# Reordering the last expert values of self attention behind its scores, and interleaving the steps of three gatings, in a decoder layer on 8 cores

## The chip, the cores and the metric

The kernel runs on the 8 cores of one Trainium2 chip. Each core runs the same program on its own data and none talks to another. Each core has five engines that run side by side and meet through semaphores: TensorE (PE; its weight loads are listed as PEld), VectorE (DVE), ScalarE (ACT), GpSimd (POOL) and SyncE (SP), which here only issues DMAs. The metric is the device time of the slowest core in microseconds (us).

## What is computed

A decoder layer of width 128 over two sequences of 512 tokens: a state-space mixer, a cross attention over 77 tokens, and a block of self attention and feed-forward, both of which mix 8 experts by a gating. A layer norm stands behind each. The change touches the gatings and the self attention:

```python
def _gating(flat_hs, sim, gates, min_experts):            # min_experts = 2
    logits = _normalize(flat_hs, -1) @ _normalize(sim, 0) - jax.nn.sigmoid(gates)
    gated = jax.nn.relu(logits)
    mask = (gated > 0).astype(gated.dtype)
    inactive = jnp.sum(mask, axis=1) == 0
    _, idx = jax.lax.top_k(logits, min_experts)
    onehot = jnp.sum(jax.nn.one_hot(idx, logits.shape[-1], dtype=gated.dtype), axis=1)
    mask = jnp.where(inactive[:, None] & (onehot > 0), 1.0, mask)
    return jax.nn.softmax(jnp.where(mask > 0, gated, -jnp.inf), axis=-1)

n1 = _layernorm(x, ln1_w, ln1_b)
rw = _gating(n1, smha_sim, smha_gates, 2)
q = jnp.einsum('btc,ech,bte->bth', n1, q_proj, rw)        # k and v in the same way
scores = jnp.einsum('bth,bsh->bts', q, k) * scale          # causal
attn = jnp.einsum('bts,bsh->bth', softmax(scores), v)
hs = x + jnp.einsum('bth,ehc,bte->btc', attn, o_proj, rw)
n2 = _layernorm(hs, ln2_w, ln2_b)
rw2 = _gating(n2, moe_sim, moe_gates, 2)
inter = gelu(jnp.einsum('btc,eci->btei', n2, w1))
out = hs + jnp.einsum('btei,eic,bte->btc', inter, w2, rw2)
```

## The kernel before

Four cores share a sequence. Each of them computes the mixer, the cross attention and the keys and values of self attention for all 512 tokens, and the rest (queries, scores, output, experts) for its own 128 tokens. Tokens are worked in two halves of 256 (`hf` 0 and 1). The order of the work on each engine is written out by hand, one program for each engine, and semaphores tie them together; on each engine instructions run in the order written.

**Keys and values.** The gating weights of a half are transposed on TensorE (`weights_t`, L726), copied by ScalarE (`weights_take`, L1500) and spread over the partitions, two experts at a time (`spread_weights`, L769). VectorE multiplies the normalised tokens by them (`weigh(g)`, L1248); TensorE then adds up keys (`keys(g)`, L782, four products of 256 columns) and values (`values(g)`, L792, eight passes of 128 columns). A pair of experts of a half is a number g: 0 to 3 are the first half, 4 to 7 the second. In the second half `keys_values(g)` runs for g = 4 to 7 (L855), with the products of the own queries (`own_queries`, L845) ahead of g = 7.

**Scores and softmax.** TensorE then waits for the queries (`aq_ready`) and the copy of the last keys (`kv_taken`), makes all scores with one f32 product of 512 columns, which the chip runs as two passes (L868), and adds the causal term through a bf16 product with the identity (L869). VectorE takes the maximum (L1288, L1289), ScalarE the exponential (L1546), TensorE transposes it (L874), ScalarE copies (L1548), and TensorE multiplies by the values (L879). `take_keys_values(1)` on ScalarE (L1525) copies keys (L1528) and values (L1530) of the second half ahead of the exponential.

**Fills.** Where TensorE would wait, `fill(name, bank)` (L399) lets it do products of 512 bf16 columns whose results nobody reads; `FILL` (L73) has their number for each place. There are six at "exp", between the scores and the transposes of the exponential.

**Gating.** VectorE works each gating in small operations: `gate_length` (L1175), `gate_ranks` (L1181) and `gate_weights` (L1200). `link` (L917) lets every one of them wait for its own end before the next operation starts. Three gatings run: m = 0 and 1 for the two halves of self attention (two blocks of 128 tokens), m = 2 for the experts of the own block. ScalarE gives the exponential of the logits for m = 0 and 1, POOL's power for m = 2 (L1690). In m = 1 POOL works at the same time on `x2_own_block` (L1637): a tensor_scalar (L1643) and a tensor_tensor (L1645) for each block after the first.

Of the kernel before, what the change touches and what calls it, by code (L numbers as in the profile page):

```python
# [19 lines left out]
ALU = mybir.AluOpType  # L20
ACT = mybir.ActivationFunctionType
AX_X = mybir.AxisListType.X
# [50 lines left out]
FILL = {"query0": 0, "S3": 0, "T3": 2, "V2": 0, "V3": 2, "parts0": 0, "norm0": 1, "norm1": 0, "weigh0": 2, "weigh1": 2, "exp": 6, "apT": 2, "weighted": 2, "norm2": 10, "n2T": 2, "gelu": 4}  # L73
# [32 lines left out]
def decoder_layer(nc, a, out):  # L106
    with ExitStack() as ctx:
        def sb(name, shape, dt=F32):
            return ctx.enter_context(nc.sbuf_tensor(name, shape, dt))
# [118 lines left out]
        g_idle, g_sum, g_total, g_rs = (sb("g_" + n, [P, KH]) for n in ("idle", "sum", "total", "rs"))  # L228
# [163 lines left out]
        def _(pe):  # L392
# [483 lines left out]
            fill("apT", Q_OWN)  # L876
            pe.wait_ge(s["apT_ready"], 1)
# [36 lines left out]
        def _(dve):  # L914
# [7 lines left out]


# [257 lines left out]
            def gate_ranks(m, blocks, at, router):  # L1181
# [5 lines left out]
                for k in range(blocks):  # L1187
# [6 lines left out]
                link(dve.tensor_tensor(shift, logit.unsqueeze(2).to_broadcast(square), logit.unsqueeze(3).to_broadcast(square),  # L1194
                                       ALU.subtract))
                link(dve.tensor_tensor(rank.rearrange("p k i j -> p k (i j)"), shift.rearrange("p k i j -> p k (i j)"),
                                       cst("tri").unsqueeze(1).to_broadcast([P, blocks, E * E]), ALU.is_gt))
                link(dve.tensor_reduce(cut(g_rank, blocks), rank, AX_X, ALU.add))

            def gate_weights(m, blocks, weights, parts=None):  # L1200

                dve.wait_ge(s["gexp_ready"], m + 1)
                link(dve.scalar_tensor_tensor(cut(g_open, blocks), cut(g_l, blocks), 0.0, cut(g_ex, blocks), ALU.is_gt, ALU.mult))
                link(dve.tensor_reduce(cut(g_sum, blocks), cut(g_open, blocks), AX_X, ALU.add))
                link(dve.tensor_scalar(cut(g_idle, blocks), cut(g_sum, blocks), 0.0, None, ALU.is_le))
                dve.scalar_tensor_tensor(cut(g_total, blocks), cut(g_idle, blocks), 2.0, cut(g_sum, blocks), ALU.mult, ALU.add)
                link(dve.scalar_tensor_tensor(cut(g_put, blocks), cut(g_rank, blocks), 1.5, wide(g_idle, blocks),
                                              ALU.is_lt, ALU.mult))
                dve.reciprocal(cut(g_rs, blocks), cut(g_total, blocks))
                link(dve.tensor_tensor(cut(g_w, blocks), cut(g_open, blocks), cut(g_put, blocks), ALU.add))  # L1210
                last = dve.tensor_tensor(weights, cut(g_w, blocks), wide(g_rs, blocks), ALU.mult)
                if parts is not None:
                    last = dve.tensor_tensor(parts[:, :, 0, :], cut(g_w, blocks), wide(g_rs, blocks), ALU.mult)
                link(last)
# [27 lines left out]
            gate_ranks(0, KH, NT, 0)  # L1242
            gate_weights(0, KH, g_rw[:, half_blocks(0)], rw_parts[:, half_blocks(0)])
# [21 lines left out]
            gate_ranks(1, KH, NT, 0)  # L1265
            gate_weights(1, KH, g_rw[:, half_blocks(1)], rw_parts[:, half_blocks(1)])
# [42 lines left out]
            gate_ranks(2, 1, LOGITS2, 1)  # L1309
            gate_weights(2, 1, rw_moe[:])  # L1310
# [19 lines left out]
        def _(act):  # L1330
# [194 lines left out]
            def take_keys_values(hf):  # L1525
                cols = slice(TH * hf, TH * (hf + 1))
                act.wait_ge(s["k_psum"], hf + 1)
                act.activation(akT[:, cols], ps[:, K_BANKS[hf], 0:TH], ACT.Copy).then_inc(s["kv_taken"], 1)  # L1528
                act.wait_ge(s["xe_used"], (E // 2) * (hf + 1))
# [5 lines left out]
            take_keys_values(0)  # L1535
# [204 lines left out]
```

## Time and profile before

| | us |
|---|---|
| median of 3 runs | 177.87 (177.57 to 177.94) |
| the profiled execution | 177.38 |
| its span on the slowest core (core 2) | 175.6 |
| spans of the other cores | 171.6 to 175.5 |
| PE busy on core 2 | 132.9 (76% of the span) |
| DVE busy | 121.9 (69%) |
| ACT busy | 73.8 (42%) |
| POOL busy | 67.3 (38%) |

The span runs from the first to the last instruction of a core. A busy share is an average over stages with different limits: the mixer, which fills the first 100 us, is bound by VectorE, and what follows is a chain through all engines. What a step is worth is therefore read from the chain that ended last and from the timeline around the step. PEclk is the share of TensorE's full clock that was granted in a stretch; 1.00 is 2.4 GHz.

### The profile page before, as it was taken

Reading aid. Unit: us, or ns where it says so; the run is one execution under the profiler, and the core shown is the slowest. Engines: PE = TensorE matmul, PEld = TensorE weight load, DVE = VectorE, ACT = ScalarE, POOL = GpSimd, SP = SyncE. Lnnn points to the kernel's source line nnn. Section 1 sums busy time; section 2 is a strip of 40 time slices with the busy share of each in tenths; the row PEclk is TensorE's granted clock in tenths of the full one; section 3 lists DMA queues with packets and bytes.
Section 4 is the critical chain, followed back from the end, with each engine's and each line's share of the span. In section 5 each row is a group of like instructions: output and inputs, shape, how many; then the busy total and the mean of one; then the engine's idle time right before and its main releaser. Section 6 shows DMA issues by size and latency. Waiting matters only on the chain.

```text
span 175.6 us, 2332 instructions; the slowest of 8 cores (171.6 to 175.6 us)
## 1 busy us (share of the span) xinstructions
PE 132.9 (76%) x802; PEld 84.9 (48%) x802; DVE 121.9 (69%) x219; ACT 73.8 (42%) x165; POOL 67.3 (38%) x65
## 2 busy tenths in 40 slices
PE   6769991899464966686577868778599899989950
PEld 6558770545131322452222535456277778846640
DVE  0257999939999999999999973967623755025373
ACT  0007789779654865453320273384102032250310
POOL 1034207996849555555755010061061800000321
PEclk9999999579999699999999999999858999999998
DMA  3899870000000000000000000000000000000000
GB/s 63 246 239 258 230 198 1 0 0 4 0 0 0 0 0 0 4 0 2 0 0 0 0 4 0 0 6 0 0 0 6 0 0 4 0 0 0 0 0 17
DMA packets 9518, 5.62 MB, mean 32 GB/s; under 512 B 840, under 2 KB 9173, under 8 KB 9506
## 3 DMA queue, kind: packets, MB, share of 16 engines
q1 hardware_dynamic: 9506, 5.47, 12.4%
q8 instruction: 6, 0.10, 0.2%
q14 instruction: 6, 0.05, 0.1%
HBM read 5.40 MB, written 0.07 MB: 31 GB/s over the span
## 4 chain that ended last, share of the span: by engine, by line
DVE 35%; PE 30%; issue 12%; ACT 10%; POOL 5%; DMA 4%; SPq 1%; DVEq 1%; POOLq 0%; ACTq 0%
DVE states L1041 13%; DVE ps L1015 7%; DMA x<-in_x 4%; PE ps L787 4%; PE ps L797 3%; PE ps L428 3%; ACT decay L1401 3%; PE ps L677 2%; PE ps L778 2%; PE ps L438 2%; PE ps L649 2%; POOL soft L1607 1%; DVE xs_max L1137 1%; PE ps L885 1%; PE ps L523 1%
## 5 line engine op out<-in xcount | busy, mean ns | idle before, releaser
L523 PE MATMUL ps<-prod,const 128*128 128x512 f32 x60 | 32.2, 663 | 3.3 <-POOL prod L1607 3.3
L1607 POOL TENSOR_TENSOR prod<-states,c_rep 128x1024 f32<-128x1024 f32 x10 | 23.7, 2371 | 16.4 <-DVE states L1041 14.7
L1041 DVE TENSOR_TENSOR_SCAN states<-decay,ps 128x1024 f32<-128x1024 f32 x11 | 25.2, 2286 | 4.0 <-ACT carry L1413 2.8
L1618 POOL TENSOR_TENSOR rstd<-var_eps,minus_half 128x2 f32<-128x2 f32 (+1 forms) x6 | 3.9, 654 | 54.4 <-DVE var_eps L1074 54.4
L1015 DVE TENSOR_TENSOR ps<-du,ps 128x1024 f32<-128x1024 f32 x16 | 19.6, 1227 | 1.0
L1401 ACT ACTIVATE decay<-delta,neg_a 128x255 f32<-128x255 f32 x44 | 18.6, 496 | 0.6 <-DVE delta L975 0.6
L523 PEld LDWEIGHTS ps<-prod,const 128*128 128x128 f32 x60 | 11.3, 204 | 14.3 <-issue 9.6
L497 PE MATMUL ps<-bc_parts,sel 96*128 96x256 bf16 x32 | 6.5, 288 | 13.9 <-DVE ps L1015 13.9
L1607 POOL TENSOR_TENSOR prod<-states,late 128x1024 f32<-128x1024 f32 x5 | 11.8, 2351 | 8.6 <-DVE states L1041 8.5
L497 PEld LDWEIGHTS ps<-bc_parts,sel 96*128 96x128 bf16 x32 | 2.6, 100 | 24.7 <-issue 24.4
L1041 DVE TENSOR_TENSOR_SCAN states<-late,ps 128x1024 f32<-128x1024 f32 x5 | 11.4, 2287 | 0.7 <-DVE ps L1023 0.6
L1420 ACT ACTIVATE c_rep<-ps 128x512 f32<-128x512 f32 x11 | 6.5, 594 | 10.3 <-PE ps L508 10.3
L403 PE MATMUL ps<-pick_bf,ident_bf 128*128 128x512 bf16 x35 | 9.8, 393 | 0.0
L1254 DVE TENSOR_TENSOR prod<-nT,ps 128x512 f32<-128x512 f32 x8 | 5.4, 685 | 6.1 <-PE ps L778 6.1
L787 PE MATMUL ps<-prod,w_k 128*128 128x256 f32 x32 | 9.5, 424 | 0.0
L797 PEld LDWEIGHTS ps<-w_v,prod 128*128 128x128 f32 x64 | 9.2, 209 | 0.5
L797 PE MATMUL ps<-w_v,prod 128*128 128x128 f32 x64 | 9.4, 294 | 0.0
L428 PE MATMUL ps<-xsT,conv_k 128*128 128x256 f32 x32 | 8.8, 430 | 0.0
L1401 ACT ACTIVATE late<-delta,neg_a 128x255 f32<-128x255 f32 x20 | 8.4, 497 | 0.0
L1464 ACT ACTIVATE xp<-xp 128x1232 f32<-128x1232 f32 x4 | 4.9, 1226 | 7.2 <-DVE xp L1148 7.2
L428 PEld LDWEIGHTS ps<-xsT,conv_k 128*128 128x128 f32 x32 | 6.9, 224 | 1.1
L1344 ACT ACT_TABLE_LOAD x1 | 1.3, 1283 | 14.1 <-PE ps L428 14.1
(241 smaller groups left out, 265.5 us busy)
## 6 DMA issues: line engine op xcount, KB each, us to landing
w<-in_L_ffn_w SPq DMA_DIRECT2D x2, 512.0 KB, 7.8
conv_k<-in_L_attn_conv_k SPq DMA_DIRECT2D x1, 512.0 KB, 5.4
w_k<-in_L_ffn_k_proj SPq DMA_DIRECT2D x1, 512.0 KB, 7.1
w_v<-in_L_ffn_v_proj SPq DMA_DIRECT2D x1, 512.0 KB, 8.8
w_q<-in_L_ffn_q_proj SPq DMA_DIRECT2D x1, 512.0 KB, 8.8
w_o<-in_L_ffn_o_proj SPq DMA_DIRECT2D x1, 512.0 KB, 7.7
const<-in_consts SPq DMA_DIRECT2D x1, 258.0 KB, 6.7
x<-in_x SPq DMA_DIRECT2D x2, 128.0 KB, 4.9
```

The source lines that it names most:

```text
L403: pe.matmul(bank(at), ident_bf[:], pick_bf[:].rearrange("p k t -> p (k t)"), start=True, stop=True)
L428: mm = pe.matmul(ps[:, conv_bank(hf, g), conv_col(hf, g):conv_col(hf, g) + TH], conv_k[:, t, P * g:P * g + P], xsT[:, g, TH * hf + t:TH * ...
L497: mm = pe.matmul(ps[:, u % 2, TH * i:TH * (i + 1)], sel32[:, 2 * m + i, :], bc_parts[:, hf, :], start=True, stop=True)
L523: mm = pe.matmul(bank(y_bank(hf)), ident, products_of[u][:, HV * i:HV * (i + 1), :], start=(m == 0 and i == 0), stop=(m == PAIRS - 1 and i ...
L787: mk = pe.matmul(ps[:, K_BANKS[hf], 0:TH], w_k[:, e, :], xe[:, g % 4, i, :], start=(e == 0), stop=(e == E - 1), skip_group_check=True)
L797: mv_ = pe.matmul(ps[:, V_BANKS[hf], P * k:P * (k + 1)], xe[:, g % 4, i, P * k:P * k + P], w_v[:, e, :], start=(e == 0 and k == 0), stop=( ...
L1015: dve.tensor_tensor(d_bu.rearrange("p (n h) t -> p n h t", n=2), du[:, hf].unsqueeze(1).to_broadcast([P, 2, HV, TH]), halves_of(u % 2).uns ...
L1041: dve.tensor_tensor_scan(states[:, u % 2].rearrange("p q t -> p (q t)"), decay[u % 3].rearrange("p q t -> p (q t)"), d_bu.rearrange("p q t ...
L1254: dve.tensor_tensor(xe[:, g % 4], nT[:, TH * hf:TH * (hf + 1)].unsqueeze(1).to_broadcast([P, 2, TH]), halves_of(spread_bank(g)), ALU.mult) ...
L1401: act.activation(decay[u % 3][:, q, 1:], delta[:, hf, h, 1:], ACT.Exp, scale=neg_a[:, h, n:n + 1]).then_inc(s["decay_ready"], 1)
L1420: act.activation(c_rep[u % 3].rearrange("p n t -> p (n t)"), bank(C_BANK), ACT.Copy).then_inc(s["crep_ready"], 1)
L1607: pool.tensor_tensor(products_of[u].rearrange("p (n h) t -> p n h t", n=2), states[:, u % 2].rearrange("p (n h) t -> p n h t", n=2), c_rep ...
```

## The change

On TensorE keys and values of the pairs 6 and 7 are taken apart: keys(6), the queries, keys(7), then the causal term as the first product of the scores' bank, the scores as two products of 256 columns (the first half waits for the first half's keys, the second for the copy of the second), and only then values(6) and values(7). The fills at "exp" go from 6 to 1. The wait for the copied values moves to the product that reads them.

On ScalarE the copy of the last values moves behind the exponential.

On VectorE `mark` counts an operation and `after` waits for one that was marked, so that independent steps of a gating can stand between. Whether a token has no open expert is now read from the greatest logit (`g_top`, a new operation in gate_ranks) and not from the sum of the open weights; the order of the steps in gate_weights changes.

```diff
-FILL = {... "exp": 6, ...}
+FILL = {... "exp": 1, ...}
...
-            for g in range(EP, 2 * EP):
-                if g == 2 * EP - 1:
-                    own_queries()
+            for g in range(EP, 2 * EP - 2):
                 keys_values(g)
-                if g + 2 < 2 * EP:
-                    spread_weights(g + 2)
+                spread_weights(g + 2)
                 if g == EP:
                     spread_own_weights()
+            keys(2 * EP - 2)
+            own_queries()
+            keys(2 * EP - 1)
+            pe.wait_ge(s["sel_ready"], 4)
+            pe.wait_ge(s["xe_ready"], 2 * EP)
+            pe.matmul(bank(A_SC), ident_bf[:], causal_bf[:], start=True, stop=True, skip_group_check=True)
             pe.wait_ge(s["aq_ready"], 1)
+            pe.wait_ge(s["kv_taken"], HALVES)
+            pe.matmul(ps[:, A_SC, 0:TH], aqT[:], akT[:, 0:TH], start=False, stop=True, skip_group_check=True)
             pe.wait_ge(s["kv_taken"], 2 * HALVES - 1)
-            pe.wait_ge(s["sel_ready"], 4)
-            pe.matmul(bank(A_SC), aqT[:], akT, start=True, stop=False)
-            pe.matmul(bank(A_SC), ident_bf[:], causal_bf[:], start=False, stop=True).then_inc(s["as_psum"], 1)
-            pe.wait_ge(s["kv_taken"], 2 * HALVES)
+            pe.matmul(ps[:, A_SC, TH:T], aqT[:], akT[:, TH:T], start=False, stop=True,
+                      skip_group_check=True).then_inc(s["as_psum"], 1)
+            values(2 * EP - 2)
+            values(2 * EP - 1)
             fill("exp", Q_OWN)
...
+            pe.wait_ge(s["kv_taken"], 2 * HALVES)
             pe.wait_ge(s["apT_ready"], 1)
...
+            def mark(ins):
+                chain[0] += 1
+                ins.then_inc(s["dve_chain"], 1)
+                return chain[0]
+            def after(count):
+                dve.wait_ge(s["dve_chain"], count)
...
             # gate_ranks, after the logits
-                link(shift)
-                link(compare)
-                link(rank)
+                shifted = mark(shift)
+                topped = mark(dve.tensor_reduce(cut(g_top, blocks), logit, AX_X, ALU.max))
+                after(shifted)
+                compared = mark(compare)
+                after(topped)
+                idle = mark(dve.tensor_scalar(cut(g_idle, blocks), cut(g_top, blocks), 0.0, None, ALU.is_le))
+                after(compared)
+                ranked = mark(rank)
+                return idle, ranked
             # gate_weights
-                link(open)
-                link(sum)
-                link(idle)
-                total
-                link(put)
-                reciprocal
-                link(sum of weights)
+                opened = mark(open)
+                after(idle)
+                after(ranked)
+                put = mark(put)
+                after(opened)
+                summed = mark(sum)
+                after(put)
+                both = mark(sum of weights)
+                after(summed)
+                link(total)
+                link(reciprocal)
+                after(both)
                 the product, and for m = 0 and 1 the same again as bf16, the remainders
...
             # ScalarE
-            take_keys_values(1)
+            take_keys(1)
             act.wait_ge(s["amax_ready"], 1)
             act.activation(ap_, bank(A_SC), ACT.Exp, ...).then_inc(s["aexp_done"], 1)
+            take_values(1)
```

In the diff of the gatings the operations stand by their names: shift is L1194, compare L1196, rank L1198, open L1203, sum L1204, idle L1205, total L1206, put L1207, reciprocal L1209, the sum of weights L1210, the product L1211 and L1213, the remainders L1216 to L1218.

## Rows read from the trace of the kernel before

**Rows 1.** Spans of the cores: span and mean granted clock of the slowest.
```profile
core 2: 175.6 us, clock 0.946
```
**Rows 2.** Windows, core 2: length, busy of five engines, granted clock, DMA, GB/s.
```profile
125.00:130.00 5.00, 3.80 (x12) 2.43 (x13) 3.24 (x12) 0.18 (x1) 2.44 (x4) 0.61 0.00 0
135.00:165.00 30.00, 27.52 (x182) 20.74 (x182) 12.53 (x39) 6.94 (x16) 5.11 (x9) 1.00 0.00 1
```
**Rows 3.** Chain that ended last, core 2: start, us of the chain, what.
```profile
128.12 1.71 PE ps L787 x4
...
147.12 1.06 PE ps L787 x4
...
150.86 0.86 PE ps L787 x4
151.72 0.89 PE ps L797 x8
152.61 0.86 PE ps L868 x2
153.47 0.23 PE ps L869
...
153.73 0.70 DVE a_max L1288
...
155.47 0.67 PE ps L874 x4
```
**Rows 4.** Timeline, core 2, around the scores: start, us, instruction, [idle before, releaser].
```profile
147.17 0.68 DVE L1254 TENSOR_TENSOR prod<-nT,ps 128x512 f32<-128x512 f32 x1
...
151.76 0.38 ACT L1528 ACTIVATE late<-ps 128x256 f32<-128x256 f32 x1 [0.59 <-PE ps L787]
...
155.47 0.66 PE L874 MATMUL ps<-const,late 128*128 128x128 f32 x4 [0.49 <-ACT late L1546]
```
**Rows 5.** Timeline, core 2, gating of the second half (m = 1).
```profile
136.53 0.29 DVE L1194 TENSOR_TENSOR g_gt<-g_l 128x128 f32<-128x128 f32 x1
...
136.73 0.60 POOL L1643 TENSOR_SCALAR x_part<-x,const 128x128 f32<-128x128 f32 x1
136.85 0.38 DVE L1196 TENSOR_TENSOR g_cmp<-g_gt,const 128x128 f32<-128x128 f32 x1
...
137.41 0.46 POOL L1645 TENSOR_TENSOR x_own<-x_own,x_part 128x128 f32<-128x128 f32 x1
...
137.59 0.31 DVE L1203 SCALAR_TENSOR_TENSOR g_open<-g_l,g_ex 128x16 f32<-128x16 f32 x1
...
138.38 0.16 DVE L1206 SCALAR_TENSOR_TENSOR g_total<-g_idle,g_sum 128x2 f32<-128x2 f32 x1
138.46 0.17 DVE L1207 SCALAR_TENSOR_TENSOR g_put<-g_rank,g_idle 128x16 f32<-128x16 f32 x1
...
138.65 0.45 POOL L1645 TENSOR_TENSOR x_own<-x_own,x_part 128x128 f32<-128x128 f32 x1
...
139.88 0.17 DVE L1218 TENSOR_TENSOR rw_parts<-g_r,rw_parts 128x16 bf16<-128x16 f32 x1
...
140.11 0.28 PE L731 MATMUL ps<-ident_bf,rw_parts 128*24 128x128 bf16 x2 [0.58 <-DVE rw_parts L1218]
```
**Rows 6.** Timeline, core 2, gating of the first half (m = 0).
```profile
121.49 0.17 DVE L1203 SCALAR_TENSOR_TENSOR g_open<-g_l,g_ex 128x16 f32<-128x16 f32 x1
...
123.37 0.17 DVE L1218 TENSOR_TENSOR rw_parts<-g_r,rw_parts 128x16 bf16<-128x16 f32 x1
...
124.49 0.28 PE L731 MATMUL ps<-ident_bf,rw_parts 128*24 128x128 bf16 x2
```
**Rows 7.** Timeline, core 2, gating of the experts (m = 2).
```profile
166.26 1.69 POOL L1690 TENSOR_TENSOR g_ex<-euler,g_l 128x8 f32<-128x8 f32 x1 [0.41 <-DVE g_l L1188]
...
167.39 1.95 PE L908 MATMUL ps<-w,late 128*128 128x128 f32 x16
168.06 0.17 DVE L1203 SCALAR_TENSOR_TENSOR g_open<-g_l,g_ex 128x8 f32<-128x8 f32 x1 [1.10 <-POOL g_ex L1690]
...
169.38 0.35 DVE L1321 SCALAR_TENSOR_TENSOR x3p<-ps,rw_moe,hx 128x128 f32<-128x128 f32 x1
```

More of the change, by code:

```diff
@@ L227, in decoder_layer @@
         g_cmp = sb("g_cmp", [P, KH, E, E])
-        g_idle, g_sum, g_total, g_rs = (sb("g_" + n, [P, KH]) for n in ("idle", "sum", "total", "rs"))
+        g_idle, g_sum, g_total, g_rs, g_top = (sb("g_" + n, [P, KH]) for n in ("idle", "sum", "total", "rs", "top"))
         g_rw = sb("g_rw", [P, K, E])
@@ L1193, in gate_ranks @@
                 square = [P, blocks, E, E]
[L1194 to L1198, printed above, removed]
@@ L1200, in gate_weights @@
-            def gate_weights(m, blocks, weights, parts=None):
-                dve.wait_ge(s["gexp_ready"], m + 1)
[L1203 to L1211, printed above, removed]
+                shifted = mark(dve.tensor_tensor(shift, logit.unsqueeze(2).to_broadcast(square),
+                                                 logit.unsqueeze(3).to_broadcast(square), ALU.subtract))
@@ new lines, in gate_ranks @@
+                topped = mark(dve.tensor_reduce(cut(g_top, blocks), logit, AX_X, ALU.max))
+                after(shifted)
+                compared = mark(dve.tensor_tensor(rank.rearrange("p k i j -> p k (i j)"), shift.rearrange("p k i j -> p k (i j)"),
+                                                  cst("tri").unsqueeze(1).to_broadcast([P, blocks, E * E]), ALU.is_gt))
+                after(topped)
+                idle = mark(dve.tensor_scalar(cut(g_idle, blocks), cut(g_top, blocks), 0.0, None, ALU.is_le))
@@ new lines, in gate_ranks, with gate_weights @@
+                after(compared)
+                ranked = mark(dve.tensor_reduce(cut(g_rank, blocks), rank, AX_X, ALU.add))
+                return idle, ranked
+            def gate_weights(m, blocks, idle, ranked, weights, parts=None):
+                dve.wait_ge(s["gexp_ready"], m + 1)
+                opened = mark(dve.scalar_tensor_tensor(cut(g_open, blocks), cut(g_l, blocks), 0.0, cut(g_ex, blocks), ALU.is_gt, ALU.mult))
+                after(idle)
+                after(ranked)
+                put = mark(dve.scalar_tensor_tensor(cut(g_put, blocks), cut(g_rank, blocks), 1.5, wide(g_idle, blocks),
+                                                    ALU.is_lt, ALU.mult))
+                after(opened)
+                summed = mark(dve.tensor_reduce(cut(g_sum, blocks), cut(g_open, blocks), AX_X, ALU.add))
+                after(put)
+                both = mark(dve.tensor_tensor(cut(g_w, blocks), cut(g_open, blocks), cut(g_put, blocks), ALU.add))
+                after(summed)
+                link(dve.scalar_tensor_tensor(cut(g_total, blocks), cut(g_idle, blocks), 2.0, cut(g_sum, blocks), ALU.mult, ALU.add))
+                link(dve.reciprocal(cut(g_rs, blocks), cut(g_total, blocks)))
+                after(both)
+                weighted = mark(dve.tensor_tensor(weights, cut(g_w, blocks), wide(g_rs, blocks), ALU.mult))
@@ L1212, in gate_weights @@
                 if parts is not None:
-                    last = dve.tensor_tensor(parts[:, :, 0, :], cut(g_w, blocks), wide(g_rs, blocks), ALU.mult)
-                link(last)
+                    weighted = mark(dve.tensor_tensor(parts[:, :, 0, :], cut(g_w, blocks), wide(g_rs, blocks), ALU.mult))
+                after(weighted)
                 if parts is not None:
@@ L1241, in _ @@
             x_finish(2)
-            gate_ranks(0, KH, NT, 0)
-            gate_weights(0, KH, g_rw[:, half_blocks(0)], rw_parts[:, half_blocks(0)])
+            idle, ranked = gate_ranks(0, KH, NT, 0)
+            gate_weights(0, KH, idle, ranked, g_rw[:, half_blocks(0)], rw_parts[:, half_blocks(0)])
             EP = E // 2
@@ L1308, in _ @@
             gate_length(2, 1, LOGITS2)
-            gate_ranks(2, 1, LOGITS2, 1)
-            gate_weights(2, 1, rw_moe[:])
+            idle, ranked = gate_ranks(2, 1, LOGITS2, 1)
+            gate_weights(2, 1, idle, ranked, rw_moe[:])
             dve.wait_ge(s["hx_ready"], 1)
```

13 lines of the change are left out of this document (8 added, 5 removed).

## Prediction, made before the changed kernel had run

> **What bounds the kernel now.** I read the spans of the cores first, then the chain that ended last, then the timeline around each place that the change touches, then the granted clock by stretch. The slowest core, core 2, spans 175.6 us [rows 1]; its execution took 177.38 us, so 1.8 us lie around the span. The median of the three runs is 177.87 us, 0.49 us above this execution; I make the sum on the trace and subtract it from both.
>
> From 135 us to the end the chain is one serial path. It goes through the gating of the second half on VectorE, a transpose and the spreads, then without a break through TensorE (keys and values of pairs 4 to 7, queries, scores), then through the softmax, the rest of the attention, the second gating of the experts and the sums. The granted clock is 1.00 there, against 0.61 in the stretch from 125 us [rows 2]. So a microsecond taken out of the chain after 135 us should be taken off the end, as long as nothing else steps in. Three places matter.
>
> **Scores and the last values.** On the chain the two last pairs cost 0.86 us for keys and 0.89 for values each; then come the two passes of the scores, 0.86, and the causal term, 0.23 [rows 3]. Scores are complete at 153.70. VectorE's maximum begins at 153.73, and after it and the exponential the transposes begin at 155.47: 1.76 us in which TensorE does its six fills and then stands idle for 0.49 [rows 3, 4].
>
> The change takes values(6) and values(7) out from ahead of the scores: 2 x 0.89 = 1.78 us earlier, so scores end at 153.70 - 1.78 = 151.92. The causal product only changes its place, and two halves of the scores have the same columns as one whole. The exponential's answer would then be there at 151.92 + 1.76 = 153.68. But values now stand between: TensorE needs 1.78 for them and one fill. Six fills end at 155.47 - 0.49 = 154.98, so one is (154.98 - 153.70) / 6 = 0.21. TensorE is free at 151.92 + 1.78 + 0.21 = 153.91, which is 0.23 after the exponential. TensorE's own work is thus the new bound of this stage, and the transposes begin at 153.91 instead of 155.47: **1.56 us**. The same from the other side: idle 0.49 and five fills of 0.21 go.
>
> What could spoil it: the second half of the scores waits for ScalarE's copy of the last keys. That copy begins 0.04 after keys end and takes 0.38 [rows 3, 4]. It was behind values(7); now causal and the first half cover it, 0.23 + 0.43 = 0.66 us, which leaves 0.24 for the wait to be seen. Without that cover it would cost up to 0.24. The queries come 0.89 earlier and keys(7) too, but what they need from VectorE is all done by 147.17 + 0.68 = 147.85 [rows 4], while queries would start behind keys(6), at 147.12 + 1.06 = 148.18 [rows 3], and reach their second four experts some 0.9 later. ScalarE's copy of the last values moves behind the exponential: 0.38 us from 153.7, done near 154.1, before the transposes' result at 153.91 + 0.67 = 154.58, so it hides. Values are then needed only for the product after that. No moved step issues a DMA, and SP's and POOL's queues stay as they are. Bounds: 1.3 (the copy's slack gone) to 1.79 (transposes when the exponential ends).
>
> **Gating of the first half.** Its last step ends at 123.37 + 0.17 = 123.54, and TensorE, still in the values of the cross attention, comes to the transpose at 124.49 [rows 6]. 0.95 us of cover: worth nothing, and one operation more costs nothing.
>
> **Gating of the second half.** This one is on the chain: TensorE waits 0.58 us for its last step [rows 5]; that is also the most that can be gained here. Operations with a wait between them start 0.20 apart when small (0.17 + 0.03). Without a wait the next starts 0.08 after: total and put, 138.38 and 138.46 [rows 5]. In the old order the open weights wait for the rank, and behind them come, each waiting for the one before, their sum, the idle flag, total with put, the reciprocal with the sum of weights, and the product twice. In the new one the idle flag comes from a maximum of the logits that runs in the shadow of the compare, and the open weights wait for no rank and start behind its reading, 0.84 after the shift's start instead of 0.96. What then counts is open, sum, total, reciprocal, product, 0.20 apart. Undisturbed, as in gating 0, the first remainder would start 1.93 after the shift instead of 2.43: 0.50 less, with one operation more.
>
> But POOL works here at the same time, on its own block: a tensor_scalar (L1643) and a tensor_tensor (L1645), three pairs, one each 1.24 us. Operations of VectorE that meet them are longer: the compare 0.38 where the shift of the same shape takes 0.29, the open weights 0.31 where gating 0 has 0.17 [rows 5, 6]. Put as a start held back, they began 0.21 after the start of L1643 and 0.32 after that of L1645. With these holds the new order runs (from the shift's start at 136.53): compare ends at 0.70, rank at 1.02, open is held to 1.21 as before and ends near 1.37; sum 1.40; the sum of weights wants 1.48 and is held to 1.64 by the second L1643, and total stands behind it till 1.72; reciprocal 1.91; product 2.11. The second L1645 starts at 2.12 [rows 5]. If the product goes first and the next is held, the last step ends at about 3.28; if the product is held, at 3.45; in the kernel before at 140.05 - 136.53 = 3.52. With nothing held after open, at 3.03. So 0.07, 0.24 or 0.49; I take the middle, **0.2 us**. The price of a hold is known only from these few rows; I keep -0.5 to 0.5.
>
> The Trainium skill (SBUF — State Buffer, Who interferes with whom) says that VectorE with two inputs in SBUF and a GpSimd instruction that reads SBUF exclude each other, and that the later one stands for the whole instruction. That they hinder each other the rows agree with. The length differs: the compare ended at 137.23, before the L1643 that it met did at 136.73 + 0.60 = 137.33 [rows 5]. By the rule taken literally this gating would lose 0.5 us instead of gaining 0.2.
>
> **Gating of the experts.** POOL's power ends at 167.95; open starts at 168.06 and the first weighted sum at 169.38 [rows 7], 1.32 us. Ranks and the new idle flag lie under the power. Afterwards the old order has seven starts in a row that count (open, sum 0.20, idle 0.20, total 0.20, put 0.08, reciprocal 0.20, sum of weights 0.08, product 0.20) plus 0.20 to the sums; the new one has open, sum, total, reciprocal, product: 4 x 0.195 = 0.78 to the product, 0.98 to the sums. POOL is idle. **0.33 us**, bounds 0.15 (two more waits in front of put) to 0.35. The experts' products (L908) run from 167.39 on for 1.95 and end at 169.34 [rows 7]; the sums reach their second four only at the fifth, after the start of the first by more than a microsecond, so they don't wait.
>
> The Trainium skill (VectorE: DVE Perf Modes, The DRAIN you can't avoid) says that leaving out semaphores between operations gains nothing, since the next waits for the pipeline to empty. Total and put, 0.08 apart with 0.16 of length, show otherwise here [rows 5]. By that rule only the count of operations would matter: one fewer here, some 0.2, and one more in the gating before.
>
> **Sum.** 1.56 + 0.2 + 0.33 = 2.1 us. On the profiled execution 177.38 - 2.1 = 175.3; on the median 177.87 - 2.1 = **175.8 us**. The bounds of the parts add to 1.3 - 0.5 + 0.15 = 0.95 and 1.79 + 0.5 + 0.35 = 2.64: 176.9 and 175.2; on the lower side I add 0.3 for the spread of the runs, 0.37 us.
>
> **Rivals.**
> 1. POOL takes gating 1's gain and more: an operation held for POOL's whole reported length. Then the sum of weights waits to 2.03, the product to 2.57, the first remainder to 3.29 and the last step ends near 4.0, 0.5 late: 1.56 + 0.33 - 0.5 = 1.4, so 176.5 us. For it: the open weights ended just as POOL did. Against: the compare. 0.13.
> 2. The change does not do what it says: queries or keys(7), now earlier, meet a wait as long as the time won, so that scores come when they came; only the gatings give 0.5: 177.3 us. Against: done by 147.85, needed from 148.18 on. 0.06, half of it within 0.2%.
> 3. Slower: TensorE's clock falls to 1.2 GHz in the stretch after 140 us. At 128.12 four keys products took 1.71 instead of 0.86 us [rows 3] at a granted clock of 0.61 [rows 2]. Six microseconds at the low level cost about 3.0; 177.87 - 2.1 + 3.0 = 178.8 us. It decides from 4.2 us at the low level on. For it: six bf16 fills give way to one. Against: 1.00 in the stretch with fills and idle [rows 2], and the change leaves TensorE with less idle time, not more. 0.05.
>
> **Chances.** Forecast 0.76, rivals 0.13, 0.06, 0.05. The range 174.9 to 176.9 holds forecast and rival 1. A measurement of this kernel can tell about 0.2% from no change. Faster: 0.76 + 0.13 + 0.03 = 0.92; within: 0.03; slower: 0.05.
>
> **What would show it.** Right: scores complete about 1.8 us sooner after the queries' operands, TensorE without idle from keys(4) to the transposes, the transposes directly behind the fill and some 0.2 after the exponential; open of the experts' gating to the first sum 1.0 instead of 1.32. From the shift of gating 1 to its last step 3.3 instead of 3.52, and VectorE's long operations again at L1645. Wrong: idle time of TensorE ahead of the second half of the scores or of keys(7); a gating 1 as long as before; a granted clock under 1.00 after 140 us.

## The result, and the profile after

The changed kernel takes 176.03 us (median of 6 runs, 174.96 to 176.12); the kernel before took 177.83 in 6 runs of the same comparison. The ratio is 0.9888, with a 95% interval of 0.987 to 0.9905: 1.1% faster, 1.80 us, and 1.7 to 2.3 us by the interval; 175.8 against 177.87 had been forecast, 2.1 us or 1.2%. In a second comparison (e10 below) the ratio was 0.9875 (0.9847 to 0.9904).

The page and the cores of the profiled execution (176.04 us):

```profile
span 174.3 us, 2327 instructions; the slowest of 8 cores (170.0 to 174.3 us)
PE 129.5 (74%) x793; PEld 83.9 (48%) x799; DVE 121.8 (70%) x222; ACT 73.8 (42%) x165; POOL 68.2 (39%) x65
```

But for TensorE's (132.9 to 129.5 us), busy times have hardly moved; what went is time on the chain. The spans of single cores are a poor ruler for it. In the kernel before, the gating of the second half begins at 132.51 us on core 4 and at 136.53 on core 2; the granted clock from 125 to 130 us was 1.00 on core 4 and 0.61 on core 2 [rows 2]. So I measure from the shift of that gating (g_gt, 128x128) to the end of the instruction with which SyncE issues the last store, on each core, and call it the **tail**. The stored data land 1.20 to 1.25 us later in every kernel here. The kernel before has 37.44 to 37.47 us on all eight cores. The changed kernel has 35.19 or 35.20 on four cores and 35.36 or 35.37 on four: 2.27 or 2.10 us less. The granted clock of the tail is 1.00 here as before; the window of after that answers to [rows 2], same columns:

```profile
135.00:165.00 30.00, 27.88 (x193) 22.49 (x196) 13.32 (x43) 7.20 (x17) 5.66 (x10) 1.00 0.00 1
```

The chain that ended last, changed kernel, core 2 (answers to [rows 3]):

```profile
147.66 1.06 PE ps L787 x4
148.72 1.78 PE ps L848 x16
150.50 0.87 PE ps L787 x4
151.37 0.05 issue
151.42 0.59 PE ps L870 x2
152.01 0.53 PE ps L872 x2
152.54 1.78 PE ps L797 x16
154.32 0.22 PE ps L403
154.54 0.46 PE ps L879 x4
```

Keys of pair 6, queries, keys of pair 7, two halves of scores (the causal product lies under the first row of L870), both values, one fill, the transposes: the chain stays on TensorE, and neither the maximum nor the exponential stands on it any more. It is not free of waits, though. TensorE loads the weights of a product ahead of it (rows PEld), and twice this load waits. The timeline of the same stretch (answers to [rows 4]):

```profile
151.40 0.38 ACT L1554 ACTIVATE late<-ps 128x256 f32<-128x256 f32 x1 [0.59 <-PE ps L787]
151.42 0.59 PE L870 MATMUL ps<-late,aqT 128*128 128x256 f32 x2
151.84 0.30 PEld L872 LDWEIGHTS ps<-late,aqT 128*128 128x128 f32 x2 [0.23 <-ACT late L1554]
151.85 0.69 PE L872 MATMUL ps<-late,aqT 128*128 128x256 f32 x2
...
152.58 0.69 DVE L1314 TENSOR_REDUCE a_max<-ps 128x1 f32<-128x512 f32 x1 [4.19 <-PE ps L872]
...
154.08 0.19 ACT L1576 ACTIVATION_READ_ACCUMULATOR late<-ps,a_nmax 128x1 f32 x1
154.16 0.38 PE L403 MATMUL ps<-pick_bf,ident_bf 128*128 128x512 bf16 x1
...
154.32 0.42 PEld L879 LDWEIGHTS ps<-const,late 128*128 128x128 f32 x4 [0.17 <-ACT late L1576]
154.36 0.38 ACT L1559 ACTIVATE late<-ps 128x256 f32<-128x256 f32 x1
154.38 0.60 PE L879 MATMUL ps<-const,late 128*128 128x128 f32 x4
...
155.02 0.60 ACT L1579 ACTIVATE late<-ps 128x512 f32<-128x512 f32 x1 [0.28 <-PE ps L879]
...
155.76 1.13 PE L885 MATMUL ps<-late 128*128 128x128 f32 x8 [0.35 <-ACT late L1579]
```

The second half of the scores (L872) waits for the copy of the last keys (L1554, done at 151.79): its two passes take 0.69 where the same two of the first half take 0.59. On every core its second pass starts 0.31 after its first, where passes without a wait start 0.22 apart, so the wait costs 0.09.

The exponential ends at 154.27 and the transposes begin 0.11 later. Their weight load has waited 0.17 for the exponential, and the copy of their result begins 0.75 after the exponential's end (155.02), as in the kernel before. So the fill and the exponential end together here. The copy of the last values (L1559) is done at 154.74, before ScalarE is wanted again at 155.02.

The gating of the second half (answers to [rows 5]):

```profile
137.29 0.29 DVE L1209 TENSOR_TENSOR g_gt<-g_l 128x128 f32<-128x128 f32 x1
...
137.62 0.37 DVE L1213 TENSOR_TENSOR g_cmp<-g_gt,const 128x128 f32<-128x128 f32 x1
...
138.17 0.45 POOL L1676 TENSOR_TENSOR x_own<-x_own,x_part 128x128 f32<-128x128 f32 x1
138.23 0.42 DVE L1224 SCALAR_TENSOR_TENSOR g_open<-g_l,g_ex 128x16 f32<-128x16 f32 x1
...
139.42 0.46 POOL L1676 TENSOR_TENSOR x_own<-x_own,x_part 128x128 f32<-128x128 f32 x1
139.44 0.47 DVE L1239 TENSOR_TENSOR rw_parts<-g_w,g_rs 128x16 bf16<-128x16 f32 x1
...
140.42 0.17 DVE L1244 TENSOR_TENSOR rw_parts<-g_r,rw_parts 128x16 bf16<-128x16 f32 x1
...
140.65 0.28 PE L731 MATMUL ps<-ident_bf,rw_parts 128*24 128x128 bf16 x2 [0.36 <-DVE rw_parts L1244]
```

From the shift to the end of L1244 it is 3.30 us, before 3.52. Two operations are held by POOL's tensor_tensor (here L1676): open, as before, and now the bf16 product. On core 0 the same place looks otherwise:

```profile
137.48 0.17 DVE L1237 TENSOR_TENSOR g_rw<-g_w,g_rs 128x16 f32<-128x16 f32 x1
137.56 0.51 POOL L1676 TENSOR_TENSOR x_own<-x_own,x_part 128x128 f32<-128x128 f32 x1
137.58 0.17 DVE L1239 TENSOR_TENSOR rw_parts<-g_w,g_rs 128x16 bf16<-128x16 f32 x1
...
137.78 0.32 DVE L1242 TENSOR_TENSOR g_r<-g_rw,rw_parts 128x16 f32<-128x16 f32 x1
```

There the bf16 product came through and POOL's operation took 0.51 instead of 0.45; only the remainder after it was held, and the gating is 0.16 shorter. These are the two values of the tail.

The gating of the experts and its sums (answers to [rows 7]):

```profile
165.17 1.68 POOL L1721 TENSOR_TENSOR g_ex<-euler,g_l 128x8 f32<-128x8 f32 x1 [0.41 <-DVE g_l L1203]
...
166.89 0.17 DVE L1224 SCALAR_TENSOR_TENSOR g_open<-g_l,g_ex 128x8 f32<-128x8 f32 x1 [1.02 <-POOL g_ex L1721]
...
167.88 0.35 DVE L1347 SCALAR_TENSOR_TENSOR x3p<-ps,rw_moe,hx 128x128 f32<-128x128 f32 x1
...
169.18 0.34 DVE L1347 SCALAR_TENSOR_TENSOR x3q<-ps,rw_moe,x3q 128x128 f32<-128x128 f32 x1
169.59 0.35 DVE L1347 SCALAR_TENSOR_TENSOR x3p<-ps,rw_moe,x3p 128x128 f32<-128x128 f32 x1
```

From open to the first sum 0.99 instead of 1.32. But the sums, 0.26 apart, have a break of 0.15 ahead of the seventh (169.18 to 169.59), which the kernel before has not.

### The profile page after: what moved, and what is told of

It reads as the page before. It is cut to its first block, busy times and chain, and to the rows that moved or that the text cites. A ratio compares the mean times of both kernels' runs of the same rounds, so it can differ in the third digit from the quotient of the medians.

```text
span 174.3 us, 2327 instructions; the slowest of 8 cores (170.0 to 174.3 us)
## 1 busy us (share of the span) xinstructions
PE 129.5 (74%) x793; PEld 83.9 (48%) x799; DVE 121.8 (70%) x222; ACT 73.8 (42%) x165; POOL 68.2 (39%) x65
## 4 chain that ended last, share of the span: by engine, by line
DVE 35%; PE 30%; issue 12%; ACT 10%; POOL 5%; DMA 4%; SPq 1%; DVEq 1%; POOLq 0%; ACTq 0%
DVE states L1056 13%; DVE ps L1030 7%; DMA x<-in_x 4%; PE ps L787 4%; PE ps L797 3%; PE ps L428 3%; ACT decay L1427 3%; PE ps L677 2%; PE ps L778 2%; PE ps L438 2%; PE ps L649 2%; POOL soft L1638 1%; DVE xs_max L1152 1%; PE ps L891 1%; PE ps L523 1%
## 5 line engine op out<-in xcount | busy, mean ns | idle before, releaser
L403 PE MATMUL ps<-pick_bf,ident_bf 128*128 128x512 bf16 x25 | 7.3, 389 | 0.6 <-issue 0.5
```

What stands on the lines that cost most here:

```text
L403: pe.matmul(bank(at), ident_bf[:], pick_bf[:].rearrange("p k t -> p (k t)"), start=True, stop=True)
```

## The experiments

All intervals below are from the starts in the timelines; on the eight cores of a kernel they agree within 0.02 us, except where two values stand. e3 to e8 have one profiled execution each, so for these the tail is given and no ratio. The table shows the tail piece by piece; "to" means from the start of the row above.

| us | before | changed | e1 | e2 | e4 | e8 | e11 |
|---|---|---|---|---|---|---|---|
| shift to transpose of weights | 3.58 | 3.20 / 3.36 | 3.58 | 3.20 / 3.36 | 2.94 | 3.08 | 3.02 |
| to the maximum | 13.62 | 11.93 | 11.93 | 13.62 | 11.93 | 11.93 | 11.92 |
| to the exponential | 0.91 | 0.91 | 0.91 | 0.91 | 0.91 | 0.91 | 0.92 |
| to its transposes | 0.83 | 0.89 | 0.88 | 0.83 | 0.89 | 0.89 | 0.88 |
| to the copy | 0.69 | 0.64 | 0.64 | 0.69 | 0.64 | 0.64 | 0.64 |
| to the product with values | 0.65 | 0.74 | 0.74 | 0.65 | 0.74 | 0.74 | 0.65 |
| to its weighing | 1.19 | 1.17 | 1.17 | 1.20 | 1.16 | 1.17 | 1.20 |
| to the residual | 2.93 | 2.93 | 2.93 | 2.93 | 2.93 | 2.93 | 2.93 |
| to POOL's power | 5.31 | 5.31 | 5.31 | 5.31 | 5.31 | 5.24 | 5.25 |
| to open | 1.80 | 1.72 | 1.80 | 1.72 | 1.72 | 1.72 | 1.72 |
| to the first sum | 1.32 | 0.99 | 1.32 | 0.99 | 0.99 | 0.99 | 0.99 |
| to the sums' join | 2.19 | 2.34 | 2.20 | 2.33 | 2.33 | 2.19 | 2.19 |
| to the end of the store's issue | 2.42 | 2.42 | 2.42 | 2.42 | 2.42 | 2.42 | 2.42 |
| tail | 37.46 | 35.19 / 35.36 | 35.83 | 36.81 / 36.97 | 34.91 | 34.85 | 34.73 |

**e1, the new order of values and scores alone.** The changed kernel with the old gate_ranks and gate_weights:

```diff
-            idle, ranked = gate_ranks(1, KH, NT, 0)
-            gate_weights(1, KH, idle, ranked, ...)
+            gate_ranks(1, KH, NT, 0)
+            gate_weights(1, KH, ...)
```

> The new order of values and scores (with its one fill and ScalarE's part) alone, the gatings as before. Tail means the time from the shift of gating 1 (g_gt, 128x128) to the end of the last store on one core: 37.44 to 37.47 us on all cores before, 35.19 to 35.37 after. Theory (the stages stand one behind the other, so the parts add): first weight transpose to VectorE's maximum 11.93 instead of 13.62, exponential to transposes 0.88 instead of 0.83, product with values 0.09 later behind its two waits; tail 35.8, time some 1.6 us (0.9%) under the kernel before. The shift to the transpose of the weights stays 3.58 and the eight sums of the experts stay at 2.19, because VectorE's program is the old one. Rival (the parts share a gain, since the gating only gives TensorE what it would wait for anyway): tail 35.3 as with both parts.

Measured: tail 35.83 on all cores, 1.63 us less; ratio to the kernel before 0.9915 (0.9886 to 0.9945). Each piece came as expected; the rival, 35.3, falls.

**e2, the interleaved gatings alone.**

```diff
-FILL = {... "exp": 1, ...}
+FILL = {... "exp": 6, ...}
-            keys(2 * EP - 2)
-            own_queries()
-            keys(2 * EP - 1)
+            for g in range(EP, 2 * EP): ...   # as in the kernel before, ScalarE too
```

> The interleaved gatings alone, with the old order of values and scores and six fills. Theory: shift to the transpose of the weights 3.20 or 3.36 instead of 3.58 (which of the two depends on whether the product or POOL's second tensor_tensor comes first), first weighted sum of the experts 0.41 sooner after POOL's power, eight sums 0.15 longer as in the changed kernel; tail 36.8 or 37.0 on each core; time 0.4 to 0.65 us (0.2 to 0.4%) under the kernel before. Rival (what gating 1 gives is lost again in front of the scores): transpose of the weights to the maximum longer than 13.62 by the same amount, tail 37.2, time within 0.2%.

Measured: 3.20 or 3.36 to the transpose, then 13.62 as before, 0.41 less to the first sum, 0.14 more in the sums; tail 36.80 to 36.84 or 36.96 to 36.97, 0.5 or 0.65 less; ratio 0.9964 (0.9935 to 0.9992). What gating 1 gives is passed on in full. The two parts add: 1.63 + 0.65 = 2.28 and 1.63 + 0.50 = 2.13, against 2.27 and 2.10 with both.

**e3, six fills again behind the values.**

```diff
-FILL = {... "exp": 1, ...}
+FILL = {... "exp": 6, ...}
```

> The changed kernel with six fills again at exp in place of one. Theory (in the changed kernel TensorE's own queue, not the exponential, is what the transposes come after, within 0.1 us): transposes 5 x 0.21 = 1.07 later after the maximum, less the 0.11 that they stand behind the exponential at most; maximum to transposes 2.75 to 2.9 instead of 1.79, tail 36.15 to 36.45. Rival (fills only take up time in which TensorE waits): maximum to transposes stays 1.8, tail 35.2 to 35.4.

Measured: the transposes stand 2.88 after the maximum (0.91 and 1.97), 1.08 more than with one fill, and the tail is 36.26 or 36.41. Timeline, core 5:

```profile
152.24 0.69 DVE L1314 TENSOR_REDUCE a_max<-ps 128x1 f32<-128x512 f32 x1 [4.19 <-PE ps L872]
...
153.74 0.19 ACT L1576 ACTIVATION_READ_ACCUMULATOR late<-ps,a_nmax 128x1 f32 x1
153.83 1.46 PE L403 MATMUL ps<-pick_bf,ident_bf 128*128 128x512 bf16 x6
...
155.12 0.60 PE L879 MATMUL ps<-const,late 128*128 128x128 f32 x4
```

The exponential is done at 153.93, and the transposes wait behind the fills until 155.12. With the values behind the scores TensorE's queue is what the transposes come after; the fills, which cost nothing before the change, would have taken back 1.08 of its 1.63 us.

**e4, POOL idle during gating 1.**

```diff
             def x2_own_block():
                 pool.wait_ge(s["x2_ready"], HALVES)
+                pool.wait_ge(s["xe_ready"], 2 * (E // 2))
```

> The changed kernel with POOL's work on its own block (L1672 to L1680) held until VectorE's last weighing of pair 7, so that POOL is idle while gating 1 runs. Theory (VectorE's operations with two inputs in SBUF stand while POOL reads SBUF): no operation of gating 1 is longer than its like in gating 0, compare 0.29, open 0.17, no two values of the shift to the transpose of the weights but 3.0 to 3.1 on every core, tail 35.0 to 35.1. POOL's block is ready some 4 us after the last weighing, before the residual needs it. Rival (the long operations belong to gating 1 whatever POOL does, for instance to ScalarE or TensorE beside them): 3.20 or 3.36 as before and the same lengths.

Measured: one value on all cores, 2.94, and tail 34.91 to 34.92. Timeline, core 4:

```profile
136.81 0.29 DVE L1209 TENSOR_TENSOR g_gt<-g_l 128x128 f32<-128x128 f32 x1
...
137.14 0.29 DVE L1213 TENSOR_TENSOR g_cmp<-g_gt,const 128x128 f32<-128x128 f32 x1
...
137.67 0.17 DVE L1224 SCALAR_TENSOR_TENSOR g_open<-g_l,g_ex 128x16 f32<-128x16 f32 x1
...
139.26 0.18 DVE L1244 TENSOR_TENSOR rw_parts<-g_r,rw_parts 128x16 bf16<-128x16 f32 x1
139.74 0.28 PE L731 MATMUL ps<-ident_bf,rw_parts 128*24 128x128 bf16 x2
```

No operation is held; the gating ends 2.63 after its shift. That is sooner than I had expected, and TensorE comes to the transpose 0.30 after VectorE is done: its own values of pair 3 are now the last. So POOL's holds make the gating 3.14 or 3.30 long instead of 2.63, and since TensorE comes no sooner, 0.26 or 0.42 of it counts.

**e5, the scores in one product behind the copy.**

```diff
-            pe.wait_ge(s["kv_taken"], HALVES)
-            pe.matmul(ps[:, A_SC, 0:TH], aqT[:], akT[:, 0:TH], start=False, stop=True, ...)
             pe.wait_ge(s["kv_taken"], 2 * HALVES - 1)
-            pe.matmul(ps[:, A_SC, TH:T], aqT[:], akT[:, TH:T], start=False, stop=True, ...)
+            pe.matmul(bank(A_SC), aqT[:], akT, start=False, stop=True, ...)
```

> The changed kernel with its scores in one product of 512 columns behind ScalarE's copy of the last keys, instead of two halves. Theory (the first half covers the copy): after the last keys TensorE has only the causal 0.21 us, the copy takes 0.04 + 0.38 and is seen some 0.1 later, so transpose of the weights to the maximum 12.1 to 12.3 instead of 11.93, tail 0.2 to 0.4 over the changed kernel's 35.20 or 35.36, idle of TensorE ahead of the scores put down to the copy (L1554). Rival (the halves cost what they cover, as two products and one wait more): 11.9 to 12.0, no idle.

Measured: 12.42 to the maximum, 0.49 over the changed kernel; tail 35.66 to 35.68 or 35.82 to 35.85. Timeline, core 5:

```profile
151.35 0.38 PE L867 MATMUL ps<-causal_bf,ident_bf 128*128 128x512 bf16 x1
...
151.55 0.39 ACT L1551 ACTIVATE late<-ps 128x256 f32<-128x256 f32 x1 [0.59 <-PE ps L787]
...
152.08 1.10 PE L870 MATMUL ps<-late,aqT 128*128 128x512 f32 x2 [0.35 <-ACT late L1551]
...
153.22 0.69 DVE L1311 TENSOR_REDUCE a_max<-ps 128x1 f32<-128x512 f32 x1 [4.68 <-PE ps L870]
```

The idle time for the copy is there, 0.35 us; the product begins 0.14 after the copy's end (151.94). Idle time counts from the recorded end of the causal product, but a product without a wait starts 0.22 after the start of the one ahead, 0.16 before its recorded end: the scores start at 152.08 instead of 151.57, 0.51 late. Their passes take 1.10 where those of L868 took 1.02 before, and the changed kernel loses 0.09 at its second half; 0.51 + 0.08 - 0.09 is 0.50, about the 0.49 measured. Not all of it is the cover: the one product has two waits in front, for the queries and for the copy, where the second half has one, and a second wait costs 0.09 in e6. The halves are thus worth 0.49, more than the 0.2 to 0.4 expected.

**e6, the wait for the copied values ahead of the fills.**

```diff
+            pe.wait_ge(s["kv_taken"], 2 * HALVES)
             fill("apT", Q_OWN)
-            pe.wait_ge(s["kv_taken"], 2 * HALVES)
             pe.wait_ge(s["apT_ready"], 1)
```

> The changed kernel with the wait for the copied values ahead of the two fills at apT, instead of between them and the wait for the copied exponential; the order of all products is the same. Theory (the 0.09 us by which the product with the values is later after the copy of the exponential, 0.74 instead of 0.65, is the second wait in front of one product): 0.65 again, tail 35.1 or 35.27. Rival (it comes from the place of the copies on ScalarE, L1559 ahead of L1579): 0.74 stays.

Measured: 0.65 (0.64 to 0.66), tail 35.11 or 35.27. Timeline, core 4, to be held against 155.02 and 155.76 in the changed kernel:

```profile
154.36 0.60 ACT L1579 ACTIVATE late<-ps 128x512 f32<-128x512 f32 x1 [0.27 <-PE ps L879]
...
155.01 1.16 PE L885 MATMUL ps<-late 128*128 128x128 f32 x8 [0.26 <-ACT late L1579]
```

The copies on ScalarE have the same order in both, so the 0.09 is the second wait, although the copy that it waits for was done at 154.74 in the changed kernel, 0.88 before the one that releases the product (155.62). From the end of that one to the product it is 0.14 behind two waits and 0.05 behind one (154.96 to 155.01 here).

**e7, five more waits on VectorE.**

```diff
-            dve.wait_ge(ld["own"], 16)
+            for _ in range(6):
+                dve.wait_ge(ld["own"], 16)
```

> The changed kernel with five more waits on VectorE, on a semaphore that has long had its value, ahead of the own block's tokens, where VectorE later waits 1.4 us for ScalarE anyway. Theory (the 0.15 us by which the eight sums of the experts are longer is a break in the fetch of VectorE's program at a fixed count of instructions): the break stands two to three sums earlier, ahead of the fifth or fourth instead of the seventh, and the sums stay at 2.34. Rival (the break is a wait for TensorE's products): it stays ahead of the seventh.

Measured: the break stands ahead of the fifth sum, as expected, and nowhere else; but it is larger, and the sums take 2.49 and not 2.34. Timeline, VectorE, core 5, the fourth and the fifth sum:

```profile
168.53 0.34 DVE L1348 SCALAR_TENSOR_TENSOR x3q<-ps,rw_moe,x3q 128x128 f32<-128x128 f32 x1
169.07 0.35 DVE L1348 SCALAR_TENSOR_TENSOR x3p<-ps,rw_moe,x3p 128x128 f32<-128x128 f32 x1 [0.20 <-DVE x3q L1348]
```

0.54 apart instead of 0.26; the tail is 35.31 to 35.34 or 35.50 to 35.51. Waits that cost nothing at their own place have moved the break two sums ahead, so it goes with the count of instructions. It is no wait for TensorE's products: the last of them had ended 0.96 before the fifth sum. What sets its size, 0.15 there and 0.28 here, is open.

**e8, fourteen waits fewer on VectorE, thirteen of them ahead of the seventh sum.**

```diff
-                dve.wait_ge(s["gates_ready"], 1)
+                if m == 0:
+                    dve.wait_ge(s["gates_ready"], 1)
-                after(idle)
                 after(ranked)
-                after(both)
-                dve.wait_ge(s["down_psum"], e // EP + 1)
+                if e % EP == 0:
+                    dve.wait_ge(s["down_psum"], e // EP + 1)
```

> The changed kernel without waits on VectorE that a later count of the same semaphore or an earlier wait already holds: for idle ahead of put, for both ahead of the product, for the gates in gatings 1 and 2, for TensorE's products at the experts but the first and the fifth. Nothing else moves. Theory (a break in the fetch of the program, which the more numerous instructions have moved into the sums): thirteen instructions fewer move it behind the sums, to where VectorE waits for POOL in the last norm; sums 2.19 instead of 2.34, tail 35.05 or 35.2. Second theory on waits (each in front of an operation costs some hundredths): put starts 0.05 sooner, without use for the chain. Rival: sums stay at 2.34 with the break ahead of the seventh.

Measured: the break is gone and the sums take 2.19. More came with it: the experts' gating reaches POOL's power in 5.24 instead of 5.31 (one wait in front of the logits instead of two), and gating 1 takes 3.08 to the transpose on all cores: each piece is earlier and meets POOL otherwise, so that now the sum of weights (0.35) and a cast (0.43) are the long ones. The second theory came true: put begins 0.03 after the rank's end, where it is 0.11 with two waits in front (e4). Tail 34.84 to 34.87.

**e9 and e11, the parts together; e10, the changed kernel again.** e9 has the edits of e4, e6 and e8 and no fill at "exp"; e11 is e9 with the one fill back; e10 is the changed kernel as it stands.

```diff
-FILL = {... "exp": 1, ...}
+FILL = {... "exp": 0, ...}      # e9; 1 in e11
```

> Four things together on the changed kernel: POOL's own block later (as in e4), no fill at exp, the wait for the copied values ahead of the fills at apT (as in e6), and the thirteen waits less (as in e8). Theory (each of them took its part from a chain on which nothing else waits): shift to the transpose of the weights 2.94 (TensorE's own values are then the last), to the maximum 11.92, exponential to transposes 0.83, product with the values 0.65 behind the copy, residual to POOL's power 5.24, sums 2.19; tail 34.6 on every core, 0.6 to 0.75 under the changed kernel and 2.85 under the kernel before, 1.6% of its time. Rival (TensorE with no fill loses its full clock in the softmax): granted clock under 1.00 between 140 and 165 us and longer products there.

> The changed kernel again, as it stands, on the chip of e9_best, for the distance between the two and for the spread of its time. Tail 35.2 and 35.36 in some mix of cores, ratio to the kernel before 0.987 to 0.9905 as measured first; e9_best 0.35 to 0.45% under it.

> e9_best with the one fill at exp put back; nothing else differs. Theory (TensorE's values end with the exponential, and a transpose that stands right behind values starts later than one behind a fill): exponential to transposes 0.89 instead of 0.92, to its copy 0.64 instead of 0.66, tail 34.7 instead of 34.79. Rival (the fill is 0.21 us of queue ahead of the transposes, as each of the five that e3_fill6 put back): exponential to transposes 1.1, tail 35.0.

Measured: e9 has a tail of 34.78 to 34.80 and a ratio of 0.9841 (0.9811 to 0.9872); e10, on the same chip, 35.16 to 35.20 or 35.33 to 35.34 and 0.9875 (0.9847 to 0.9904). e9 stayed 0.2 short of what I expected. Part of that is my ruler: the shift itself comes 0.08 sooner without the wait for the gates, and TensorE, the last one there, does not (3.02 instead of 2.94); so the tails of e8, e9 and e11 begin 0.08 sooner than the others. The rest is at the fill: without it the transposes come 0.92 after the exponential begins and their copy 0.67 later, with it (e11) 0.88 and 0.64. e11 has a tail of 34.72 to 34.74 and a ratio of 0.9828 (0.9801 to 0.9856). The transposes of e9, core 3:

```profile
152.67 0.19 ACT L1576 ACTIVATION_READ_ACCUMULATOR late<-ps,a_nmax 128x1 f32 x1
...
153.00 0.63 PE L879 MATMUL ps<-const,late 128*128 128x128 f32 x4
```

0.14 after the exponential's end, against 0.11 in the changed kernel. e11 came out as expected, but that does not show its theory. `fill` begins with a wait of its own, for the operands of the fills, done at 18.5 us. With the number of fills at 0 this wait stays, and stands beside the one for the exponential in front of the transposes. 0.14 is the distance of the products behind two waits in e5 and in the changed kernel; behind one it was 0.05 for these transposes before (155.42 to 155.47). So the 0.06 that the fill seems to give is more likely the price of this second wait; no run takes the wait out. In either case the one fill costs nothing. The granted clock from 140 to 165 us is 1.00 in both on every core, so the rival of e9 falls. e11 is the best version found: 2.73 us less tail than the kernel before. Between e11 and the changed kernel the tails are clear of each other (34.73 against 35.19 or 35.36). The interval of e11's ratio lies below that of the first comparison (0.987 to 0.9905) and overlaps with that of e10.

## Why the prediction was right, and where its steps missed

The forecast was 2.1 us; the tails show 2.10 or 2.27, and the time of the kernel 1.80 with 2.1 inside its interval. That the sum came so close is luck in part. In the step of the scores a cost of 0.23 that was forecast did not come, and two waits of 0.09 each that had no term took most of it back; around the experts 0.08 and 0.15 that were not foreseen nearly cancel. The steps, one by one:

- **What bounds.** That every piece after 135 us hands its gain on was right: the pieces of e1 and e2 add to those of both within 0.03 us, and the granted clock stayed 1.00 (rival 3 did not come; neither did rival 2, since queries and keys(7) follow without a gap on the chain).
- **Scores.** Forecast 1.78 us sooner, measured 13.62 - 11.93 = 1.69. The two halves take 0.59 + 0.53 with the causal product inside (1.17 with the issue time in front), where the old order took 0.86 + 0.23 = 1.09 [rows 3]. The 0.09 is the wait of the second half for the copy of the last keys.
- **The new bound.** TensorE's queue has no slack, as e3 shows: five fills cost their full 1.08. But the 0.23 by which it was to hold up the transposes did not come. They start 0.06 later after the exponential begins than before (0.89 against 0.83), and the copy of their result 0.01 later (1.53 against 1.52). The forecast had values and fill begin when the scores are complete; by the rows the values start at 152.38, 0.16 before the recorded end of the scores at 152.54, and from the maximum to the transposes it is 1.80 instead of 1.96. At the transposes the step as a whole gave 1.62 instead of 1.56 (13.62 + 0.91 + 0.83 = 15.36 against 11.93 + 0.91 + 0.89 = 13.73).
- **The cover of the last keys' copy.** Wrong: 0.24 was to be left for the wait to be seen, and the second half lost 0.09 to it. The idle time ahead of the second half that was named as a sign of being wrong came, as 0.23 of its weight load. The cover of 0.66 was counted from the end of the keys, but the causal product starts 0.16 before that end, and the weight load is due ahead of its product. The price without the cover was put at up to 0.24, the figure for what was left of the cover; e5 shows 0.49, of which some 0.09 is its second wait.
- **"Values are then needed only for the product after that."** True of the values, but not of their wait: it costs 0.09 as the second wait in front of that product (e6). The step counted waits moved as free; this one was behind the chain's last releaser.
- **Gating 1.** Forecast 0.07, 0.24 or 0.49, with 0.2 taken; measured 0.22 or 0.38 at the transpose. The holds at the compare, at open and at the second tensor_tensor stood where they had been placed; the one at the sum of weights did not come (0.18 long), and total behind it took 0.23 instead. The last step came at 3.30 on four cores where 3.28 had been worked out for the product first. The 0.07 case did not come; instead on the other four cores both products came ahead of POOL. The 3.03 that stood for nothing held after open still had the hold on open in it; without POOL the last step ends at 2.63 (e4).
- **Rival 1** is out: the compare and open began 0.21 and 0.32 after POOL's operations did, as before. The bf16 product ended at 139.91 with 0.17 of its own, so it began 0.32 after L1676 at 139.42. The Trainium skill (SBUF — State Buffer, Who interferes with whom) has the later of the two stand: the trace agrees, in both directions (POOL's 0.51 on core 0, where VectorE was first). That it stands for the whole instruction the trace does not show: POOL's reported 0.60 and 0.45 us are longer than the holds of 0.21 and 0.32.
- **Gating of the experts.** 0.33 forecast from open to the first sum, 0.33 measured. Two things around it were missing. Open itself starts 0.08 sooner after POOL's power (1.80 to 1.72): it had two waits in front, for the rank and for POOL, and now has one. And the sums lost 0.15: the forecast counted the added operations and waits as hidden at their own place, which they are, but not that they move the break in VectorE's program into a stretch that sets the end (e7, e8). The two nearly cancel.
- The Trainium skill (VectorE: DVE Perf Modes, The DRAIN you can't avoid) has the next operation wait for an empty pipeline, semaphore or not, and adds that a next operation that is not held starts earlier. The trace agrees with the addition: with POOL idle (e4) independent small steps start 0.08 to 0.12 apart and dependent ones some 0.20, so for these sizes leaving out waits did gain.

## What to carry to other kernels

When work is moved to fill a wait, take out the fillers that stood there: what cost nothing beside a wait costs its full length once the engine is never idle (e3, 1.08 of 1.63 us). Where the steps of one engine hold up those of another, those of the engine that has time should start after the critical ones, not beside them (e4), and a wait that is long satisfied should stand ahead of the last one, at a place where the engine is still busy (e6, 0.09 us). When a wait is to be covered, count from the starts of products and include the weight load (the 0.09 at L872). Measure a change inside a serial tail from a common point on every core: here the tails tell 0.05 us apart, while the spans vary by 4 us.

## What the runs showed of the hardware that was not expected

- A second wait in front of an operation that is next on the chain costs 0.08 to 0.09 us even if it is satisfied. On TensorE, from the releaser's end to the product: 0.14 behind two waits (changed kernel, e5, e9) against 0.05 behind one (kernel before, e6, e11). On VectorE: 0.11 against 0.03 from the rank to put, and 5.31 against 5.24 up to the power (both e8). From POOL's power to open it is 1.80 against 1.72, where the order of the steps changed too.
- VectorE's stream has a break of 0.13 to 0.28 us at a place that moves with the number of instructions ahead of it (e7, e8). That it is the fetch of the program is argued from this, not shown by a record.
- Hundredths of a microsecond decide which of VectorE's product and POOL's operation goes first. Seven traces here have the changed gating 1 with POOL beside it (the changed kernel, e2, e3, e5, e6, e7, e10), on 56 cores in all. Where the bf16 product is recorded up to 0.018 after POOL's start, it went first on all 17 cores; where 0.019 to 0.021 after, it was held on 22 of 39. That gives one program two times, 0.16 us apart, from core to core and execution to execution.
